# Channel statistics of the product summed in the product stage from a shifted product, and the output projection computed early and kept in SBUF

## The chip, the cores and the metric

The kernel runs on one core of a Trainium2 chip. The metric is device time in microseconds from start to end of one execution; lower is better. The engines are named as in the profile: PE (TensorE matmuls), PEld (its weight loads), DVE (VectorE), ACT (ScalarE), POOL (GpSimd) and SP (SyncE, which here only issues DMAs).

## The reference, cut to what matters

The input is x of shape (1, 384, 384, 128): 147,456 tokens of 128 channels. A triangle-style update is added to x, and a small mixture of experts to that.

```python
act   = layernorm(x)                                  # over channels
left  = mask * (ln(act) @ Wl + bl) * sigmoid(ln(act) @ Wgl + bgl)
right = mask * (ln(act) @ Wr + br) * sigmoid(ln(act) @ Wgr + bgr)
gate  = sigmoid(ln(act) @ Wg + bg)
prod  = einsum('bikc,bjkc->bijc', left, right)        # one 384x384 product per channel c
out   = (layernorm(prod; cg, cb) @ Wo + bo) * gate    # layernorm over the 128 channels
x     = x + out
t     = layernorm(x as tokens)
# per expert (64): softmax over all tokens, top 8 tokens, pooled, two-layer gelu MLP,
# the result weighted and scattered back onto those tokens; x = x + that
```

## The kernel before, in words

Four blocks run one after the other, each with a barrier behind it.

- `prepare` folds layer-norm scales and means into the weights. The weight of the output projection, `wo_c`, has its column means taken out, so a constant over channels added to a token's product does not change the projection.
- `project` (about the first 1,050 us) normalises x, projects it and writes the two gated sides to DRAM. Neither the change nor the prediction touches it.
- `multiply` (the product stage) loops over the 128 channels. Per channel ACT copies the raw sides into a rounded upper part (`hi`, two activations, line 635), DVE takes the rest (`lo`, two subtractions of 1,152 columns with both inputs in SBUF, line 667), PE runs 27 matmuls of 384 columns (lines 699, 701, 703), and three PSUM tiles of 128x384 are copied to SBUF (`prod`, one by ACT at line 640, two by DVE at line 676) and stored to `prod_d` in DRAM. `hi`, `lo` and the PSUM tiles have two buffers each, `prod` has three. POOL has nothing to do here.
- `finish_rows` (the finish stage) loops over 192 pairs of rows. A pair has two halves `h`, and each half has three tiles of 128 tokens. One software step of the loop works on different pairs in different functions; the offsets are constants (TURN, WEIGH, PRODUCT and so on). Per pair:
  - SP loads the product (`load`), x (`load_x`) and the normalised x (`load_normal`), and stores the result (`store`), all in one queue in that order.
  - PE transposes the normalised x (`tokens`, line 922), computes the gate (`gate`, line 937), transposes the product (`product`, line 930) seven pairs ahead, projects it (`outward`, line 944), transposes the normalised result (`tokens1`, line 961) and computes logits (line 968).
  - ACT copies and activates those PSUM tiles (lines 992, 997, 1003, 1013) and takes the exponentials once in four pairs (line 1021).
  - DVE scales the projection and adds the bias in place in PSUM (`bias`, six instructions a pair, line 1064: one input is the PSUM tile, the other `bo_bc` in SBUF), multiplies by the gate (`apply_gate`, two a pair, line 1072: one input is `gates` in SBUF, the other the PSUM tile), takes statistics of the result (`x1_records`, line 1047) and of the transposed product (`product_records`, six a pair, line 1053), and searches the eight largest logits once in four pairs (lines 1082, 1090).
  - POOL adds x (`residual`, two a pair, line 852), normalises (`x1_normalise`, line 861), and once in four pairs turns the collected statistics into scales (`variances` and `scales`, lines 297 to 338, rows of 48 columns).
- `experts` is the short last block.

Each engine takes its instructions in the order of the program and waits on counting semaphores between them.

## Time and profile before

| | |
|---|---|
| median of 3 runs | 2940.11 us |
| lowest, highest | 2937.95, 2941.96 us |
| the profiled execution, its own time | 2946.54 us |
| its span, first to last instruction | 2944.8 us |
| busy in the span: PE, DVE, ACT, POOL | 93%, 85%, 66%, 55% |
| mean granted clock of TensorE | 0.971 of 2.4 GHz |

The profiled execution is one run beside the three; it took 6.4 us more than their median. Busy shares are means over blocks that differ: POOL is idle throughout `multiply` and near 77% busy in `finish_rows`. Durations of matmuls are modelled ends of pipelined work, so distances between starts are the better measure for PE.

### The profile page before, as it was taken

How to read it: one execution, taken by the hardware profiler on the slowest of the kernel's cores; microseconds unless marked ns; L12 is line 12 of the kernel's file. 1: busy time of each engine (PE TensorE's matmuls, PEld its weight loads, DVE VectorE, ACT ScalarE, POOL GpSimd, SP SyncE). 2: the span in 40 equal slices, each digit the busy share in tenths (PEclk: the TensorE clock that was granted, in tenths of full speed). 3: DMA queues.
4: the chain of work that ended last, by engine and by line, in shares of the span. 5: the costliest groups of instructions: out<-in, count | busy, mean ns of one | idle time of the engine just before them, and what ended most of it. 6: DMA issues, size and time to landing. Idle time of an engine off the chain costs nothing. (4 is left out here: it accounts for less than half of the span.)

```text
span 2944.8 us, 76038 instructions
## 1 busy us (share of the span) xinstructions
PE 2745.0 (93%) x17607; PEld 2309.1 (78%) x17607; DVE 2501.7 (85%) x7434; ACT 1955.3 (66%) x4347; POOL 1611.2 (55%) x3823
## 2 busy tenths in 40 slices
PE   6999999999999579999999899999999999999945
PEld 4777777777777479999999888888888888888813
DVE  5999999999999457777777699999999999999943
ACT  4999999999999445555555446666666666666630
POOL 4777777777777200000000068777777777777851
PEclk9999999999999789999999999999999999999957
DMA  4999999999999989999999599999999999999937
GB/s 121 276 317 314 318 324 314 315 314 316 315 318 323 276 340 359 371 361 364 357 354 356 223 328 274 274 266 271 271 269 271 266 270 272 270 270 270 294 132 263
DMA packets 916816, 867.04 MB, mean 294 GB/s; under 512 B 26055, under 2 KB 814029, under 8 KB 904461
## 3 DMA queue, kind: packets, MB, share of 16 engines
q1 hardware_dynamic: 865036, 790.22, 85.9%
q10 hardware_dynamic: 51200, 75.51, 6.8%
q8 instruction: 29, 0.48, 0.1%
q0 software_dynamic: 512, 0.53, 0.1%
q14 instruction: 39, 0.31, 0.0%
HBM read 487.99 MB, written 377.75 MB: 294 GB/s over the span
## 5 line engine op out<-in xcount | busy, mean ns | idle before, releaser
L458 DVE SCALAR_TENSOR_TENSOR stage<-ps_w,mask_T,gates 128x256 f32 (+1 forms) x1152 | 501.9, 479 | 71.0 <-ACT gates L565 56.0
L667 DVE TENSOR_TENSOR lo<-raw,hi 128x1152 fp32r<-128x1152 f32 x256 | 336.2, 1355 | 203.3 <-ACT hi L635 131.9
L526 PE MATMUL ps_w<-w_hi,xT_hi 128*128 128x512 f32 x1152 | 506.3, 440 | 0.4 <-DVE xT_lo L445 0.4
L635 ACT ACTIVATE hi<-raw 128x1152 fp32r (+1 forms) x256 | 304.8, 1241 | 283.8 <-PE ps_p L703 233.6
L527 PE MATMUL ps_w<-w_lo,xT_hi 128*128 128x512 f32 x1152 | 455.5, 395 | 0.0
L528 PE MATMUL ps_w<-w_hi,xT_lo 128*128 128x512 f32 x1152 | 455.3, 395 | 0.0
L565 ACT ACTIVATE gates<-ps_w 128x256 f32<-128x256 f32 x1152 | 403.4, 382 | 75.6 <-PE ps_w L528 57.0
L699 PE MATMUL ps_p<-hi 128*128 128x384 f32 x1152 | 392.5, 341 | 63.4 <-DVE lo L667 59.8
L852 POOL TENSOR_TENSOR x<-branch,x 128x384 f32<-128x384 f32 x384 | 376.9, 1003 | 130.8 <-DVE branch L1072 109.9
L997 ACT ACTIVATE gates<-ps_g 128x384 f32<-128x384 f32 x384 | 189.0, 492 | 349.0 <-PE ps_g L937 347.7
L550 ACT ACTIVATE xn<-xin,small 128x128 f32<-128x128 f32 x960 | 409.1, 490 | 9.9 <-POOL small L493 9.9
L332 POOL TENSOR_TENSOR small<-st 128x48 f32<-128x48 f32 x51 | 17.3, 339 | 711.2 <-DVE st L1053 711.2
L703 PE MATMUL ps_p<-hi,lo 128*128 128x384 f32 x1152 | 386.6, 336 | 0.0
L701 PE MATMUL ps_p<-lo,hi 128*128 128x384 f32 x1152 | 386.3, 335 | 0.0
L937 PEld LDWEIGHTS ps_g<-wg_c,xnT 128*128 128x128 f32 x2304 | 287.1, 191 | 115.9 <-issue 112.3
L937 PE MATMUL ps_g<-wg_c,xnT 128*128 128x128 f32 x2304 | 338.3, 283 | 5.5 <-ACT gates L997 5.2
L1064 DVE SCALAR_TENSOR_TENSOR ps_y<-ps_y,small,bo_bc 128x128 f32<-128x128 f32 x1152 | 314.1, 347 | 17.3 <-issue 14.7
L944 PE MATMUL ps_y<-wo_c,prodT 128*128 128x128 f32 x2304 | 293.6, 277 | 18.4 <-DVE branch L1072 18.4
L944 PEld LDWEIGHTS ps_y<-wo_c,prodT 128*128 128x128 f32 x2304 | 272.2, 192 | 29.8 <-DVE branch L1072 29.6
L526 PEld LDWEIGHTS ps_w<-w_hi,xT_hi 128*128 128x128 f32 x1152 | 217.8, 189 | 97.0 <-issue 60.2
L861 POOL TENSOR_TENSOR x1n<-x,small 128x768 f32<-128x768 f32 x192 | 282.8, 1473 | 0.8 <-POOL small L326 0.4
L699 PEld LDWEIGHTS ps_p<-hi 128*128 128x128 f32 x1152 | 216.8, 188 | 83.4 <-DVE lo L667 63.4
(196 smaller groups left out, 5841.8 us busy)
## 6 DMA issues: line engine op xcount, KB each, us to landing
sides_scratch<-stage SPq DMA_DIRECT2D x144, 1024.0 KB, 7.4
raw<-sides_scratch SPq DMA_DIRECT2D x96, 1536.0 KB, 8.4
xin<-in_x_dram SPq DMA_DIRECT2D x192, 384.0 KB, 5.1
normal_scratch<-xn SPq DMA_DIRECT2D x192, 384.0 KB, 6.8
product_scratch<-prod ACTq DMA_DIRECT2D x128, 576.0 KB, 8.4
prodT<-product_scratch SPq DMA_DIRECT2D x192, 384.0 KB, 4.0
xn<-normal_scratch SPq DMA_DIRECT2D x192, 384.0 KB, 3.5
x<-in_x_dram SPq DMA_DIRECT2D x192, 384.0 KB, 4.7
```

The source lines that it names most:

```text
L458: dve.scalar_tensor_tensor(stage[:, bass.ds(buf, 1), t, :, :, ii // 2, :, ii % 2].rearrange("p b s g c -> p (b s g) c"), ps_w[tile][:, 0:2 ...
L526: pe.matmul(dst[:], hi[:, at], w_hi[:], start=True, stop=False)
L527: pe.matmul(dst[:], hi[:, at], w_lo[:], start=False, stop=False)
L528: pe.matmul(dst[:], lo[:, at], w_hi[:], start=False, stop=True).then_inc(proj_done, 1)
L550: last = act.activation(xn[:, k, t, :], xin[:, k, t * C:(t + 1) * C], ACT.Identity, bias=s[:, 5, at:at + 1], scale=s[:, 3, at:at + 1])
L565: act.activation(gates[:, tile, :], ps_w[tile][:, 2 * C:4 * C], ACT.Sigmoid).then_inc(sig_done, 1)
L699: pe.matmul(ps[k * RT + r][:], hi[k][:, 0, t, at], hi[k][:, 1, t, :], start=(t == 0), stop=False)
L701: pe.matmul(ps[k * RT + r][:], hi[k][:, 0, t, at], lo[k][:, 1, t, :], start=False, stop=False)
L703: last = pe.matmul(ps[k * RT + r][:], lo[k][:, 0, t, at], hi[k][:, 1, t, :], start=False, stop=(t == T - 1))
L852: pool.tensor_tensor(x1[:, k, h, :], branch[:, k % 2, h, :], xin[:, k, h, :], ALU.add).then_inc(x1_done, 1)
L937: last = pe.matmul(ps_g[:, t * C:(t + 1) * C], xnT[pair.k % 2 * 2 + h][:, t * P:(t + 1) * P], wg_c[:], start=True, stop=True)
L944: last = pe.matmul(ps_y[h][:, t * C:(t + 1) * C], prodT[pair.k][:, h, t * P:(t + 1) * P], wo_c[:], start=True, stop=True)
```

## The change

In `multiply` the product is stored less a pivot, which is the product of channel 0 at the same place (`pivot`, in SBUF). As the pivot does not depend on the channel, the variance over channels and the projection by `wo_c` stay what they were. All three PSUM tiles of a channel now go through DVE (a subtraction with the PSUM tile and `pivot` as inputs; no copy by ACT is left). ACT squares the stored tiles (`squares_of`, three activations of 384 columns a channel, from SBUF into two buffers `square`), and POOL adds each square onto `squares` (three additions of 384 columns a channel, both inputs in SBUF). At the end of the stage nine transposes and three scalings turn the sums into the layout of tokens in the same tensor `squares_T`, which stays in SBUF.

In `finish_rows` the transposes of the product and their records on DVE are gone. `outward` moves to the place of `product`, seven pairs ahead; a 129th column in `wo_c` makes it give twice the channel mean, so its moving side has 129 columns. It writes four PSUM tiles, and ACT copies each to `y_all` in SBUF, eight pairs deep (`keep_outward`, two activations of 387 columns a pair). `bias` and `apply_gate` of DVE then work on `y_all`, so both of their tensor inputs are in SBUF. POOL's `variances` takes 24 columns from records in place of 48, and two further operations build the other 24 from the means and `squares_T`. The product has two load buffers in place of eight, x four in place of eight, its store is issued one step later. Some small tensors of `experts` now lie in `squares_T`.

```diff
@@ multiply
-            def copy(ch):
-                act.wait_ge(summed, ch.number(1, RT))
-                after(act, stored[ch.k % DEEP], ch.group(DEEP) * 16)
-                act.activation(prod[:, ch.k % DEEP, 0, :], ps[ch.k % U * RT][:], ACT.Copy).then_inc(copied_a, 1)
+            def squares_of(ch):
+                for r in range(RT):
+                    after(act, added, ch.number(r - 1, RT))
+                    act.activation(square[:, (ch.k * RT + r) % 2], prod[:, ch.k % DEEP, r, :],
+                                   ACT.Square).then_inc(squared, 1)
...
@@ multiply, DVE
-                for r in range(1, RT):
+                for r in range(RT):
                     dve.wait_ge(summed, ch.number(r + 1, RT))
...
-                    last = dve.tensor_copy(prod[:, ch.k % DEEP, r, :], ps[ch.k % U * RT + r][:])
-                last.then_inc(copied_v, 1)
+                        after(dve, squared, ch.number((1 - DEEP) * RT, RT))
+                    last = dve.tensor_tensor(prod[:, ch.k % DEEP, r, :], ps[ch.k % U * RT + r][:], pivot[:, r, :],
+                                             ALU.subtract)
+                last.then_inc(copied, 1)
...
+                for r in range(RT):
+                    pool.wait_ge(squared, ch.number(r + 1, RT))
+                    pool.tensor_tensor(squares[:, r, :], squares[:, r, :], square[:, (ch.k * RT + r) % 2],
+                                       ALU.add).then_inc(added, 1)
+                pool.drain()
...
@@ finish_rows
-    LOAD, PRODUCT, LOAD_X, TURN, WEIGH = 8, 7, 4, 2, 1
+    LOAD, PRODUCT, LOAD_X, TURN, WEIGH = 8, 7, 1, 2, 1
...
-    XN, LOAD_XN = 4, 5
+    XN, LOAD_XN = 4, 4
+    STORE = 2
     X1N = 4
+    PR = 2
+    XR = 4
+    CY = C + 1
...
-        prodT = [sb(f"prodT{n}", [C, 2, N]) for n in range(U)]
-        xin = sb("x3", [P, U, 2, T * C])
+        prodT = [sb(f"prodT{n}", [C, 2, N]) for n in range(PR)]
+        y_all = sb("y3", [P, U, 2, T * CY])
+        xin = sb("x3", [P, XR, 2, T * C])
...
@@ variances, POOL
+                    pool.tensor_tensor(s[:, 0, at], means, means, ALU.mult)
+                    pool.drain()
+                    pool.tensor_tensor(s[:, 1, at].rearrange("p (r t) -> p r t", t=T),
+                                       squares_T[:, :, bass.ds((oldest + skip).number(0, 2), rows)].rearrange("p t r -> p r t"),
+                                       s[:, 0, at].rearrange("p (r t) -> p r t", t=T), ALU.subtract)
+                    pool.drain()
...
@@ PE
-            def product(pair, h):
...
             def outward(pair, h):
-                after(pe, gated, pair.number(h - 1, 2))
+                if h == 0:
+                    pe.wait_ge(prod_in[pair.k % PR], pair.group(PR, 1) * 16)
+                after(pe, y_kept, pair.number(h - 3, 2))
...
-                    for stage, at in ((gate, weigh), (tokens, turn), (product, pair + PRODUCT),
+                    for stage, at in ((gate, weigh), (tokens, turn), (outward, pair + PRODUCT),
                                       (tokens1, back)):
...
@@ ACT
+            def keep_outward(pair, h):
+                act.wait_ge(y_done, pair.number(h + 1, 2))
+                after(act, gated, pair.number(h + 1 - 2 * U, 2))
+                act.activation(y_all[:, held(pair), h, :], ps_y[pair.k % 2 * 2 + h][:], ACT.Copy).then_inc(y_kept, 1)
...
@@ DVE
-            def product_records(pair, h):
...
-                y = ps_y[h]
+                y = y_all[:, held(pair), h]
                 for t in range(T):
-                    last = dve.scalar_tensor_tensor(y[:, t * C:(t + 1) * C], y[:, t * C:(t + 1) * C],
+                    last = dve.scalar_tensor_tensor(y[:, t * CY:t * CY + C], y[:, t * CY:t * CY + C],
                                                     s[:, t:t + 1], bo_bc[:], ALU.mult, ALU.add)
...
-                dve.scalar_tensor_tensor(branch[:, pair.k % 2, h, :], gates[:, pair.k % 2, h, :], 1.0, ps_y[h][:],
+                dve.scalar_tensor_tensor(branch[:, pair.k % 2, h, :].rearrange("p (t c) -> p t c", t=T),
+                                         gates[:, pair.k % 2, h, :].rearrange("p (t c) -> p t c", t=T), 1.0,
+                                         y_all[:, held(pair), h].rearrange("p (t c) -> p t c", t=T)[:, :, 0:C],
                                          ALU.add, ALU.mult).then_inc(gated, 1)
```

The order of DVE in `finish_rows`, from the branch that ends the loop, before the change (a pair is bias, gate, records of the result, records of the product):

```order
L81 COMPARE_AND_BRANCH
L1064 SCALAR_TENSOR_TENSOR ps_y<-ps_y,small,bo_bc 128x128 x6
L1072 SCALAR_TENSOR_TENSOR branch<-gates,ps_y 128x384 x2
L1047 BN_STATS st<-x 128x6 x6
L1053 BN_STATS st<-ps_o 128x6 x6
L1090 MAX_INDEX top_i<-top_v,logits 128x8
```

The same place after the change (`y` is `y_all`, in SBUF):

```order
L81 COMPARE_AND_BRANCH
L1127 SCALAR_TENSOR_TENSOR y<-y,small,bo_bc 128x128 x6
L1135 SCALAR_TENSOR_TENSOR branch<-gates,y 128x384 x2
L1116 BN_STATS st<-x 128x6 x6
L1155 MAX_INDEX top_i<-top_v,logits 128x8
```

The six product records left, and the first eight instructions read `y` where they read `ps_y`.

The order of ACT inside the loop of `multiply`, one channel, before the change:

```order
L635 ACTIVATE hi<-raw 128x1152
L635 ISA
L635 ACTIVATE hi<-raw 128x1152
L645 ISA
L645 DMA product_scratch<-prod 128x3x384
L638 REGISTER_ALU
L640 ACTIVATE prod<-ps_p 128x384
```

and after it:

```order
L644 ACTIVATE hi<-raw 128x1152
L644 ISA
L644 ACTIVATE hi<-raw 128x1152
L654 ISA
L654 DMA product_scratch<-prod 128x3x384
L48 REGISTER_ALU
L649 ACTIVATE square<-prod 128x384 x2
L48 REGISTER_ALU
L649 ACTIVATE square<-prod 128x384
```

One copy left ACT and three squares came; the third stands behind a wait for POOL's addition of the first.

## Rows read from the trace of the kernel before

**Rows 1.** Stretches: start:end, us, busy PE, PEld, DVE, ACT, POOL, PEclk, DMA share, GB/s.

```profile
1720.00:1730.00 10.00, 9.62 (x80) 8.86 (x80) 10.00 (x43) 3.77 (x9) 7.64 (x19) 1.00 1.09 372
2250.00:2500.00 250.00, 244.36 (x1972) 208.75 (x1970) 246.13 (x914) 161.03 (x328) 193.43 (x319) 1.00 0.93 269
2815.00:2840.00 25.00, 17.70 (x57) 7.59 (x56) 4.63 (x7) 11.47 (x22) 10.22 (x18) 0.50 0.00 0
```

**Rows 2.** Single lines: ns min/median/max, first and last start in us.

```profile
L676 DVE COPY prod<-ps_p x256: 544/551/560, 1056.6 to 1678.0; 128x384 f32<-128x384 f32 x128
L852 POOL TENSOR_TENSOR x<-branch,x x384: 991/1003/1016, 1705.2 to 2800.3; 128x384 f32<-128x384 f32 x192
```

**Rows 3.** Timeline of one channel of the product stage, ACT, then DVE.

```profile
1306.66 1.23 ACT L635 ACTIVATE hi<-raw 128x1152 fp32r x1 [2.27 <-PE ps_p L703]
1307.80 1.23 ACT L635 ACTIVATE hi<-raw 128x1152 fp32r x1
1309.65 0.49 ACT L640 ACTIVATE prod<-ps_p 128x384 f32<-128x384 f32 x1 [0.62 <-DMA product_scratch<-prod]
...
1308.37 2.62 DVE L667 TENSOR_TENSOR lo<-raw,hi 128x1152 fp32r<-128x1152 f32 x2 [1.46 <-PE ps_p L703]
```

**Rows 4.** Lines in 1800:2600 of the finish stage: busy us, mean ns, idle before.

```profile
L852 POOL TENSOR_TENSOR x<-branch,x 128x384 f32<-128x384 f32 x274 | 268.9, 1003 | 98.3 <-DVE branch L1072 84.9 <-issue 13.4
L1064 DVE SCALAR_TENSOR_TENSOR ps_y<-ps_y,small,bo_bc 128x128 f32<-128x128 f32 x822 | 224.1, 347 | 12.1 <-issue 10.1
L861 POOL TENSOR_TENSOR x1n<-x,small 128x768 f32<-128x768 f32 x137 | 201.8, 1473 | 0.0
L1053 DVE BATCH_NORM_STATS2 st<-ps_o 128x6 f32<-128x128 f32 x822 | 173.6, 278 | 0.0
L1072 DVE SCALAR_TENSOR_TENSOR branch<-gates,ps_y 128x384 f32<-128x384 f32 x274 | 137.9, 543 | 0.0
```

**Rows 5.** Timeline of POOL's small operations in the finish stage.

```profile
2301.95 0.27 POOL L316 TENSOR_TENSOR small<-small 128x48 f32<-128x48 f32 x1
...
2304.01 0.29 POOL L326 TENSOR_TENSOR small<-small 128x48 f32<-128x48 f32 x1
...
2316.82 0.34 POOL L332 TENSOR_TENSOR small<-st 128x48 f32<-128x48 f32 x1
...
2320.42 0.29 POOL L305 TENSOR_TENSOR small<-small 128x48 f32<-128x48 f32 x1
```

**Rows 6.** Timeline of PE in the finish stage.

```profile
2313.33 0.94 PE L937 MATMUL ps_g<-wg_c,xnT 128*128 128x128 f32 x6
...
2314.43 0.49 PE L930 MATMUL ps_o<-ident,prodT 128*128 128x128 f32 x3
...
2314.76 0.49 PE L961 MATMUL ps_t<-ident,x1n 128*128 128x128 f32 x3
...
2318.97 0.94 PE L937 MATMUL ps_g<-wg_c,xnT 128*128 128x128 f32 x6
```

**Rows 7.** Timeline of the experts block, POOL and DVE.

```profile
2847.07 3.51 POOL L1255 MEMSET spread<- 128x4096 f32 x1
...
2857.26 1.65 POOL L1258 DMA_INDIRECT xg<-out_dram,idx_u  x1 [6.67 <-DVE idx_u L1305]
2859.22 1.57 POOL L1258 DMA_INDIRECT xg<-out_dram,idx_u  x1 [0.30 <-issue]
2861.09 0.89 POOL L1258 DMA_INDIRECT xg<-out_dram,idx_u  x1 [0.30 <-issue]
...
2849.73 0.88 DVE L1288 TENSOR_SCALAR group<-p 64x8 uint32<-64x8 uint32 x1
...
2856.87 1.00 DVE L1298 SCALAR_TENSOR_TENSOR xgn<-place,p8f,mi 64x768 f32<-64x768 f32 x1
...
2858.97 1.01 DVE L1298 SCALAR_TENSOR_TENSOR xgn<-place,p8f,mi 64x768 f32<-64x768 f32 x1
```

**Rows 8.** DMA issues of the page: count, KB each, us to landing.

```profile
prodT<-product_scratch SPq DMA_DIRECT2D x192, 384.0 KB, 4.0
```

More of the change, by code:

```diff
@@ L590, in multiply @@
         prod = sb("prod", [P, DEEP, RT, N])
+        pivot = sb("pivot", [P, RT, N])
+        square = sb("square", [P, 2, N])
+        squares = squares_T
         ps = [pb(f"ps_p{n}", [P, N]) for n in range(U * RT)]
@@ L652, in step @@
                     store(ch - 1)
[L653 to L654 removed]
+                    squares_of(ch - 1)
             steps(act, step, C, BODY, 1, first=2)
@@ L685, in _, with step @@
             steps(dve, step, C, BODY, 1, first=2)
+            dve.wait_ge(turned, RT)
+            for r in range(RT):
+                dve.tensor_scalar(squares_T[:, :, r * P:(r + 1) * P], ps[r][:].rearrange("p (t i) -> p t i", t=T),
+                                  4.0 / C, 4 * LN_EPS, ALU.mult, ALU.add)
+        @block.gpsimd
+        def _(pool):
+            pool.memset(squares[:], 0.0).then_inc(cleared, 1)
+            pool.wait_ge(cleared, 1)
+            def step(ch):
+                if not ch.exists():
+                    return
+                for r in range(RT):
+                    pool.wait_ge(squared, ch.number(r + 1, RT))
+                    pool.tensor_tensor(squares[:, r, :], squares[:, r, :], square[:, (ch.k * RT + r) % 2],
+                                       ALU.add).then_inc(added, 1)
+                pool.drain()
+            steps(pool, step, C, BODY, 0, first=2)
         @block.tensor
@@ L786, in late, with held @@
             return isinstance(pair.q, int) and pair.number() >= LATE
+        def held(pair):
+            return (pair.k + 1) % U
         def columns(step, kind, h):
@@ L829, in step @@
                     load_x(pair + LOAD_X)
-                if (pair - ADD).exists():
-                    store(pair - ADD)
+                if (pair - STORE).exists():
+                    store(pair - STORE)
                 if isinstance(pair.q, int) and HALF - 8 <= pair.number() < HALF - 8 + GR:
@@ L877, in variances @@
                 s = small[:, slot(last)]
-                half_variance(pool, st[:, slot(last)].rearrange("p a u h t s -> p (a u h t) s"), s)
+                half = BATCH * 2 * T
+                half_variance(pool, st[:, slot(last)].rearrange("p u h t s -> p (u h t) s"), s[:, :, half:2 * half])
+                newest = last + PRODUCT
+                oldest = newest - (BATCH - 1)
+                skip, some = 0, BATCH
+                if isinstance(step.q, int):
+                    skip = min(max(0, -oldest.number()), BATCH)
+                    some = min(max(0, HALF - oldest.number()), BATCH)
+                    if some - skip < BATCH:
+                        pool.memset(s[:, 1, 0:half], 1.0).then_inc(one_set, 1)
+                        ones_set[0] += 1
+                        pool.wait_ge(one_set, ones_set[0])
+                if some > skip:
+                    rows = 2 * (some - skip)
+                    first = held(oldest) + skip
+                    means = y_all[:, first:first + some - skip].rearrange("p u h (t c) -> p (u h t) c", t=T)[:, :, C]
+                    at = slice(skip * 2 * T, some * 2 * T)
+                    pool.tensor_tensor(s[:, 0, at], means, means, ALU.mult)
[4 more added lines that the diff above has]
+                    pool.drain()
                 first_root(pool, s[:, 3], s[:, 1], s[:, 0])
@@ L923, in tokens @@
                 last.then_inc(xT_done, 1)
-            def product(pair, h):
-                if h == 0:
-                    pe.wait_ge(prod_in[pair.k], pair.group(U, 1) * 16)
-                after(pe, o_stats, pair.number(h - 1, 2))
-                for t in range(T):
-                    last = pe.transpose(ps_o[h][:, t * C:(t + 1) * C], prodT[pair.k][:, h, t * P:(t + 1) * P], ident[:])
-                last.then_inc(oT_done, 1)
             def gate(pair, h):
@@ L1026, in step @@
                 for h in range(2):
-                    for stage, at in ((gate, weigh), (tokens, turn), (tokens1, back)):
+                    for stage, at in ((gate, weigh), (tokens, turn), (keep_outward, pair + PRODUCT), (tokens1, back)):
                         if at.exists():
@@ L1034, in step @@
                     exponentials(ended)
-            steps(act, step, HALF, U, TURN, first=2, more=8)
+            steps(act, step, HALF, U, PRODUCT, first=2, more=8)
         @block.vector
@@ L1099, in step @@
                             stage(at, h)
-                if (pair + PRODUCT).exists():
-                    for h in range(2):
-                        product_records(pair + PRODUCT, h)
                 ended = pair - SEARCH
@@ L1108, in step, with experts @@
                     places(ended)
-            steps(dve, step, HALF, U, PRODUCT, first=2, more=8)
-def experts(nc, tensors, out_tokens, ident, cand_v, cand_i, exp_sum, w1_a, weight1,
+            steps(dve, step, HALF, U, 0, first=2, more=8)
+def experts(nc, tensors, out_tokens, ident, cand_v, cand_i, exp_sum, w1_a, squares_T, weight1,
             weight2):
```

126 lines of the change are left out of this document (66 added, 60 removed).

## The prediction

> **What bounds the kernel now.** I read the stretches first, because the blocks have different limits, then single lines for the period of each loop, then timelines inside one period.
>
> The product stage runs from 1,051 to 1,678 us. The two DVE copies of a channel start at 1056.6 us for the first and 1678.0 us for the last [rows 2]; 127 channels and one copy (0.5 us) lie between, so a channel takes (621.4 - 0.5) / 127 = 4.89 us. PE, ACT and DVE share it in a chain: PE frees a buffer, ACT makes `hi` in two activations (from 1306.66 to 1307.80 + 1.23 = 1309.03, so 2.37 us), DVE starts the first `lo` 1.71 us after the first `hi` began and takes 2.62 us for both, then PE may start [rows 3]. ACT then has one copy of 0.49 us and is idle before the next `hi` for 1 to 2 us. POOL does nothing.
>
> The finish stage: POOL's two additions a pair run from 1705.2 to 2800.3 us [rows 2], so 192 pairs in about 1,098 us, 5.72 us a pair; in the steady part 274 of them, 137 pairs, fill 800 us, 5.84 us a pair [rows 4]. DVE is busy 246.13 of 250 us, which is 5.75 of the 5.84 us [rows 1]. PE is no less bound: one period with no gap between its groups is 2318.97 - 2313.33 = 5.64 us [rows 6]. So two engines are full, and taking work from one gains nothing unless the other sheds some too.
>
> POOL is the third. In four pairs it has 4 x (1.97 + 1.47) = 13.8 us of additions and normalising (two additions of 1003 ns overlap slightly, and one of 1473 ns) [rows 4], 2316.82 to 2320.71 = 3.9 us for `variances`, 2301.95 to 2304.30 = 2.35 us for `scales` [rows 5], and some 0.4 us for keeping candidates: 20.4 us, 5.1 us a pair. Of this its instructions hold it for 193.43 / 250 x 5.84 = 4.5 us [rows 1]; the rest lies between small operations that depend on each other.
>
> **What the change removes.** In the finish stage DVE loses six records a pair: 173.6 us in 137 pairs, 1.27 us [rows 4], 1.2 net of overlap. DVE's own work becomes 5.75 - 1.2 = 4.55 us. PE loses two groups of three transposes, each 2314.76 - 2314.43 = 0.33 us from start to start [rows 6]: 5.64 - 0.66 = 4.98 us; the 129th column adds under 1% of the twelve projection records, nothing. ACT gains two copies of about 0.49 us: 161.03 / 250 x 5.84 = 3.76 [rows 1] becomes 4.75 us, still below the others. POOL gains two small operations in four pairs, each about 0.27 + 0.14 us of gap [rows 5]; five others halve their columns, which I price at nothing, so that the sum errs upward. 5.1 + 0.8/4 = 5.3 us at most. If nothing else changed, POOL's 5.3 would be the new bound, with the 2% that the present period has over its own: about 5.35 us a pair.
>
> Buffers and queues: the product load now waits for the projection two pairs back, and it stands in SP's queue behind `load_normal` and ahead of `load_x` and `store`. From one projection done to the use of the buffer is one and a half periods, 8 us, against 4.0 us to landing [rows 8]. Hidden. DMA is no limit either: the first pairs moved 372 GB/s, the steady part 269 [rows 1]. ACT's new copy can hold ACT until DVE has gated the pair before, since the slot of `y_all` must be free; PE's projection is then behind ACT. That is a slack of about one pair, so it costs nothing until DVE is late by a period.
>
> **What it adds: POOL and DVE at one port.** Today every large DVE input pair in the finish stage has one side in PSUM, and in the product stage, where `lo` reads two SBUF tensors, POOL is idle. POOL's additions last 991 to 1016 ns all through [rows 2]: nobody disturbs it. The only place where both meet is the short experts block. There the first two indirect DMAs of POOL, which read their indices from SBUF, last 1.65 and 1.57 us, the third 0.89 us. The first began 0.39 us into a DVE operation with two SBUF inputs (2856.87 to 2857.87) and the second 0.25 us into another (2858.97 to 2859.98); the excess, 0.76 and 0.68 us, is about what was left of each, 0.61 and 0.76 [rows 7]. The other way round, a DVE operation on 8 elements lasted 0.88 us and ended at 2850.61, just as POOL's memset ended at 2850.58 [rows 7]. So the two engines exclude each other for whole instructions. The Trainium skill (SBUF — State Buffer, Who interferes with whom) says the same as a rule: a DVE instruction with two SBUF inputs contends with a GpSimd instruction that reads SBUF, and the one that comes second is blocked until the first has finished. The rows show POOL waiting for such a DVE instruction; that DVE waits for a POOL instruction that reads, no row here shows. By the rule both wait and the sum below stands; if only POOL waited it would still have its own work plus DVE's to sit out, so the sum would be nearly the same.
>
> The change makes this the normal state in both stages.
>
> *Product stage.* `lo` (2.62 us) and POOL's three additions (3 x 1.0 us, the price of line 852, the same shape [rows 2]) exclude each other: a channel cannot be under 5.6 us. The three DVE subtractions have one PSUM input and lie beside POOL: 3 x 0.54 us by line 1072 [rows 4]. The order can cost more. The squares come after `hi`; the first addition is ready about 2.9 us after `hi` began, just when the second `lo` is due. If `lo` goes first it ends at 1.71 + 2.62 = 4.33, the addition at 5.33, the third square, which waits for it, at 5.9, and only then ACT starts the next `hi`. So 5.6 to 6.0 us; I take the middle, 5.8: (5.8 - 4.89) x 128 = +116 us (bounds +91 and +142).
>
> *Finish stage.* `bias` is 224.1 / 137 = 1.64 us and `apply_gate` 137.9 / 137 = 1.01 us a pair [rows 4], now with two SBUF inputs: 2.65 us against everything that POOL does. Lower bound: POOL's holding time 4.5 + 0.05 plus 2.65 = 7.2 us, DVE using every gap between small operations. Upper bound: POOL's whole 5.3 plus 2.65, and six bias operations that no longer overlap each other, 347 ns each in place of 257 (1.63 us for six, [rows 4]), +0.54: 8.5 us. DVE's remaining 1.9 us runs beside POOL in either case. Handing over in turns uses some gaps and loses some overlap; I take 7.7, a little under the middle. (7.7 - 5.84) x 192 = +357 us (bounds +261 and +511).
>
> *Ends.* The prologue of the finish stage loads seven pairs through two buffers, and nine transposes, three scalings and the last additions stand between the stages: +5 us.
>
> Sum: 116 + 357 + 5 = +478 us. Against the profiled execution, 2946.5 + 478 = 3,425; it stood 6.4 us over the median of 2940.1, so the median becomes about **3,415 us**. With both bounds low +357, high +658: 3,295 to 3,600, the likeliest case's own range.
>
> **The rivals.**
> 1. *The engines do not exclude each other here* (the two slow indirect DMAs were slow for another reason, such as being the first). Then 5.35 us a pair: (5.35 - 5.84) x 192 = -94, and 0 to +13 us in the product stage, where ACT then has 2.37 + 3 x 0.49 us and one wait of about 0.7 in 4.89. About 2,855 us, faster. Against: two cases with matching remainders, and the return to 0.89 as soon as the long DVE operations end. It decides by one thing: whether POOL's 1003 ns stays 1003 ns beside `bias`.
> 2. *They share the port instead of locking it*, so that about half of the overlap is lost: finish (5.35 + 7.7)/2 = 6.5 us, +127; product stage +50. About 3,120 us.
> 3. *PE's clock falls.* At 7.7 us PE would work 4.98 of each pair, 65%. In 2815:2840, where PE waits for others in each step, the granted clock is 0.50 [rows 1], the level of 1.2 GHz; there it stands idle for 7.3 of 25 us. If that happened all along, 2 x 4.98 = 9.96 us a pair: (9.96 - 5.84) x 192 + 121 = +912, about 3,850 us. Against: at that level PE would be always busy, and the product stage, at 4.7 of 5.8 us, has pauses near 1 us only.
>
> **How the numbers follow.** Chances: locking as summed 0.70; half of it 0.10; none 0.16; clock 0.04. The range 2,950 to 3,600 takes in the first two and leaves out 2 in 10. A measurement of this kernel tells about 0.2% (6 us) from no change. Faster is rival 1, less a tenth in which it comes out even or its gain is eaten in the product stage: 0.15; same 0.02; slower 0.83.
>
> **What the profile after would show.** Right: POOL additions beside `lo` and `bias` with a median well over 1003 ns, or DVE `bias` well over 347 ns; the period of `lo` near 5.8 us and of line 902 (the old 852) near 7.7 us; PE idle about a third in the finish stage, waiting for ACT's copies, which wait for DVE. Wrong: unchanged durations on both engines, which is rival 1; a period of 7.2 or less with DVE waiting for ACT or PE would mean that something else ends last; a granted clock of 0.5 in the finish stage is rival 3. The sum is most fragile in the finish stage, where its bounds are 250 us apart.

## The result, and the profile after

The changed kernel takes **3150.15 us** (median of 4 runs, 3148.88 to 3151.99) against 2941.03 us before (2937.95 to 2943.59): a ratio of 1.0706, interval 1.0689 to 1.0722, so 7.1% or 209 us slower. The direction and the stated range held. The size did not: the sum had +478 us, more than twice of what came. One of the four executions of p_one below ran at a mean granted clock of 0.648 and took 3774.89 us; it is left out of that run's time.

The periods of the two loops (the time from one channel or pair to the next) say where it went. First single lines of the kernel after: DVE's product copies (L689, the old L676) and its `lo`, then POOL's additions of squares, its residual (L902, the old L852), and DVE's bias (L1127, the old L1064). Columns as in [rows 2].

```profile
L689 DVE TENSOR_TENSOR prod<-ps_p,pivot x384: 537/544/558, 1054.0 to 1750.5; 128x384 f32<-128x384 f32 x192
L675 DVE TENSOR_TENSOR lo<-raw,hi x256: 1344/1360/2209, 1047.5 to 1743.3; 128x1152 fp32r<-128x1152 f32 x128
L715 POOL TENSOR_TENSOR squares_T<-squares_T,square x384: 992/1027/2247, 1060.6 to 1754.0; 128x384 f32<-128x384 f32 x192
L902 POOL TENSOR_TENSOR x<-branch,x x384: 987/1047/1322, 1789.9 to 3006.3; 128x384 f32<-128x384 f32 x192
L1127 DVE SCALAR_TENSOR_TENSOR y<-y,small,bo_bc x1152: 322/346/1557, 1779.4 to 3004.2; 128x128 f32<-128x128 f32 x192
```

- Product stage: from the first copy to the last lie 127 channels and two copies more (two thirds of a channel at most; I count 127.67): 696.5 / 127.67 = 5.46 us a channel, against 4.89 [rows 2]. (5.46 - 4.89) x 128 = +73 us.
- Finish stage: 1216.4 / 191.5 = 6.35 us a pair, against 5.72 [rows 2]. 0.63 x 192 = +121 us.
- Between them: from the last copy to the first residual 1789.9 - 1750.5 = 39.4 us, against 1705.2 - 1678.0 = 27.2 [rows 2]: +12 us.

Together +206 of the 209 us. The medians of `lo` and of the bias are those of an undisturbed instruction, but the maxima are not: `lo` reaches 2209 ns where its shortest takes 1344, and the bias 1557 ns where its shortest takes 322. The cost sits in some instructions of each kind, and a median hides it.

In the product stage both engines pay. In 1200:1700 `lo` takes 1671 ns in the mean and an addition 1420; in p_one below, where they do not hinder each other, it is 1351 and 1021. That is 2 x 0.32 = 0.64 us a channel on DVE and 3 x 0.40 = 1.20 on POOL; the period grows by 0.57.

Now who pays in the finish stage. Lines of 2000:2600 after, with columns as in [rows 4]:

```profile
L1127 DVE SCALAR_TENSOR_TENSOR y<-y,small,bo_bc 128x128 f32<-128x128 f32 x557 | 307.8, 617 | 7.8 <-issue 6.6
L902 POOL TENSOR_TENSOR x<-branch,x 128x384 f32<-128x384 f32 x185 | 194.8, 1073 | 69.0 <-DVE branch L1135 48.9 <-issue 19.3
...
L911 POOL TENSOR_TENSOR x1n<-x,small 128x768 f32<-128x768 f32 x92 | 137.8, 1498 | 0.0
...
L1135 DVE SCALAR_TENSOR_TENSOR branch<-gates,y 128x384 f32<-128x384 f32 x186 | 104.7, 601 | 0.0
...
L340 POOL TENSOR_TENSOR small<-small 128x24 f32<-128x24 f32 x24 | 18.1, 753 | 3.5
```

Stretches of the kernel after (columns as in [rows 1]):

```profile
2250.00:2500.00 250.00, 207.89 (x1560) 176.65 (x1560) 246.36 (x590) 171.17 (x375) 198.20 (x310) 0.95 0.82 246
2000.00:2900.00 900.00, 746.96 (x5570) 635.53 (x5568) 887.62 (x2121) 613.20 (x1339) 717.79 (x1115) 0.94 0.81 243
```

In the 900 us of the second row POOL begins 278 residuals, 139 pairs, so the steady period is 6.47 us. DVE's bias costs 307.8 / (557 / 6) = 3.32 us a pair where it cost 1.64 [rows 4], and the gate 104.7 / 93 = 1.13 where it cost 1.01. That is 1.80 us, and 4.55 (DVE's own work without the records) + 1.80 = 6.35 us is nearly all of the period: DVE is busy 887.62 of 900 us. POOL's residual went from 1003 to 1073 ns, its normalising from 1473 to 1498 ns, together +0.17 us a pair. Its small operations lose more in sum: the one of line 340 takes 753 ns in the mean, and 234 in f_psum below. Over all its instructions POOL is busy 717.79 / 139 = 5.16 us a pair, and 510.32 / 112 = 4.56 for the same ones in 2000:2600 of f_psum, so it pays 0.61 us. **DVE pays three times what POOL pays**, and DVE is the engine that is full. What is late next is read from the waits (engine, line waited for, releaser: us, times, longest) in 2000:2900:

```profile
ACT gates L1061 <- DVE branch L1135: 210.0, 114, 2.6
PE ps_g L1001 <- ACT gates L1061: 152.7, 106, 3.1
POOL x L902 <- DVE branch L1135: 74.4, 55, 2.0
```

PE waits for ACT, ACT for DVE, and POOL for DVE too: POOL has time left.

The timeline shows single meetings. DVE, then POOL, of the kernel after (columns as in [rows 3]):

```profile
2502.95 4.41 DVE L1127 SCALAR_TENSOR_TENSOR y<-y,small,bo_bc 128x128 f32<-128x128 f32 x6
...
2516.88 1.78 DVE L1127 SCALAR_TENSOR_TENSOR y<-y,small,bo_bc 128x128 f32<-128x128 f32 x6
```

```profile
2503.58 2.15 POOL L902 TENSOR_TENSOR x<-branch,x 128x384 f32<-128x384 f32 x2 [0.38 <-issue]
2505.69 1.51 POOL L911 TENSOR_TENSOR x1n<-x,small 128x768 f32<-128x768 f32 x1
...
2516.93 0.27 POOL L334 TENSOR_TENSOR small<-st 128x24 f32<-128x24 f32 x1
...
2518.38 1.31 POOL L340 TENSOR_TENSOR small<-small 128x24 f32<-128x24 f32 x1
```

The same six bias instructions take 4.41 us beside two residuals and the normalising, and 1.78 us beside small operations of 24 columns. POOL's turn to wait is the last row: 1.31 us for 24 columns, ending at 2519.69, just behind DVE's two gates (2518.57 to 2519.59).

### The profile page after: what moved, and what is told of

The parts are those of the page before. It is cut to its first block and busy times, and to the rows that moved or that the text cites. A ratio compares the mean times of both kernels' runs of the same rounds, so it can differ in the third digit from the quotient of the medians.

```text
span 3147.9 us, 74742 instructions
## 1 busy us (share of the span) xinstructions
PE 2695.9 (86%) x16464; PEld 2253.7 (72%) x16464; DVE 2751.7 (87%) x6417; ACT 2208.8 (70%) x4987; POOL 2259.8 (72%) x4310
## 5 line engine op out<-in xcount | busy, mean ns | idle before, releaser
L715 POOL TENSOR_TENSOR squares_T<-squares_T,square 128x384 f32<-128x384 f32 x384 | 530.2, 1407 | 202.9 <-ACT square L649 202.9
L1127 DVE SCALAR_TENSOR_TENSOR y<-y,small,bo_bc 128x128 f32<-128x128 f32 x1152 | 634.5, 616 | 34.4 <-ACT y L1066 19.9
L675 DVE TENSOR_TENSOR lo<-raw,hi 128x1152 fp32r<-128x1152 f32 x256 | 412.2, 1651 | 152.4 <-ACT hi L644 141.3
L1001 PEld LDWEIGHTS ps_g<-wg_c,xnT 128*128 128x128 f32 x2304 | 312.3, 206 | 319.1 <-issue 316.6
L1001 PE MATMUL ps_g<-wg_c,xnT 128*128 128x128 f32 x2304 | 361.7, 297 | 204.6 <-ACT gates L1061 204.1
L902 POOL TENSOR_TENSOR x<-branch,x 128x384 f32<-128x384 f32 x384 | 403.9, 1072 | 139.2 <-DVE branch L1135 99.7
L732 PE MATMUL ps_p<-hi 128*128 128x384 f32 x1152 | 400.2, 347 | 117.7 <-DVE lo L675 117.0
L1010 PE MATMUL ps_y<-wo_c,prodT 128*128 128x129 f32 x2304 | 345.7, 290 | 14.4 <-DMA prodT<-product_scratch 14.4
L1010 PEld LDWEIGHTS ps_y<-wo_c,prodT 128*128 128x128 f32 x2304 | 312.5, 206 | 17.5 <-DMA prodT<-product_scratch 17.4
L649 ACT ACTIVATE square<-prod 128x384 f32<-128x384 f32 x384 | 187.2, 522 | 161.8 <-POOL squares_T L715 157.5
```

What stands on the lines that cost most here:

```text
L675: dve.tensor_tensor(lo[ch.k % U][:, side].rearrange("p t (i z) -> p (t i) z", z=2), part(ch, side), hi[ch.k % U][:, side].bitcast(F32).rea ...
L715: pool.tensor_tensor(squares[:, r, :], squares[:, r, :], square[:, (ch.k * RT + r) % 2], ALU.add).then_inc(added, 1)
L732: pe.matmul(ps[k * RT + r][:], hi[k][:, 0, t, at], hi[k][:, 1, t, :], start=(t == 0), stop=False)
L902: pool.tensor_tensor(x1[:, k, h, :], branch[:, k % 2, h, :], xin[:, k % XR, h, :], ALU.add).then_inc(x1_done, 1)
L1001: last = pe.matmul(ps_g[:, t * C:(t + 1) * C], xnT[pair.k % 2 * 2 + h][:, t * P:(t + 1) * P], wg_c[:], start=True, stop=True)
L1010: last = pe.matmul(ps_y[pair.k % 2 * 2 + h][:, t * CY:(t + 1) * CY], prodT[pair.k % PR][:, h, t * P:(t + 1) * P], wo_c[:], start=True, sto ...
```

## The experiments

Each is an edit of the changed kernel, except the two that measure the disputed cost by itself. Ratios are to executions of the kernel before that were made beside each experiment (medians 2941.54 to 2942.81 us). In the expectations, theory L is that DVE and POOL exclude each other for whole instructions when DVE reads two SBUF inputs, and rival C is that the period comes from the coupling of the engines through fewer buffers.

**The second inputs of bias and gate in PSUM** (f_psum). It frees two PSUM tiles by halving `ps_y`, so PE and ACT are tied more closely than after.

```diff
-                    last = dve.scalar_tensor_tensor(y[:, t * CY:t * CY + C], y[:, t * CY:t * CY + C],
-                                                    s[:, t:t + 1], bo_bc[:], ALU.mult, ALU.add)
+                    last = dve.scalar_tensor_tensor(ps_b[h][:, t * C:(t + 1) * C], y[:, t * CY:t * CY + C],
+                                                    s[:, t:t + 1], ps_b[h][:, N:N + C], ALU.mult, ALU.add)
...
-                                         y_all[:, held(pair), h].rearrange("p (t c) -> p t c", t=T)[:, :, 0:C],
+                                         ps_b[h][:, 0:N].rearrange("p (t c) -> p t c", t=T),
```

> The changed kernel, but in the finish stage bias reads its second input from a PSUM copy of bo_bc and writes to PSUM, and the gate reads that: no large DVE instruction there has two SBUF inputs any more. Price: the projection has two PSUM tiles in place of four. Theory L (the two engines exclude each other at the SBUF read port, and DVE, which ends last, pays for it): bias falls from a mean of 616 to about 347 ns, POOL's additions to 1003 ns, the finish stage from 6.35 to 5.35 to 5.6 us a pair, the total from 3150 to about 2980 us. Rival C (the time went into the new coupling of ACT, DVE and SP by fewer buffers): nothing gained, or slower, since there are fewer buffers still: 3150 or more.

Measured: 2935.03 us, ratio to before 0.997 (0.9951 to 0.999), 215 us below the changed kernel and 45 below what theory L expected. The single line of the residual, and lines of 2000:2600:

```profile
L903 POOL TENSOR_TENSOR x<-branch,x x384: 987/1002/1016, 1775.4 to 2787.3; 128x384 f32<-128x384 f32 x192
```

```profile
L903 POOL TENSOR_TENSOR x<-branch,x 128x384 f32<-128x384 f32 x224 | 219.7, 1002 | 27.3 <-issue 22.9
L1131 DVE SCALAR_TENSOR_TENSOR ps_b<-y,small,ps_b 128x128 f32<-128x128 f32 x672 | 183.7, 351 | 69.4 <-POOL small L328 58.0 <-issue 9.5
...
L340 POOL TENSOR_TENSOR small<-small 128x24 f32<-128x24 f32 x28 | 6.6, 234 | 4.1
```

The bias is back at 351 ns mean, POOL's residual at 1002 with a maximum of 1016, and the period is 1011.9 / 191.5 = 5.28 us. Nothing else that the change brought (the load buffers, ACT's copies, the closer PE) costs anything at that period. Now DVE waits for POOL's small operations, and POOL waits for no other engine in this stretch, so POOL is the next bound; PE is nearly full as well, busy 569.01 of the 600 us.

**Only the bias's second input in PSUM, the gate as after** (f_bias). `ps_y` is halved here too.

```diff
-                                                    s[:, t:t + 1], bo_bc[:], ALU.mult, ALU.add)
+                                                    s[:, t:t + 1], ps_b[h][:, N:N + C], ALU.mult, ALU.add)
```

> As f_psum, but only bias is relieved (second input in PSUM, result still in y_all in SBUF); the gate still has two SBUF inputs. Theory L: bias near 347 ns; the gate, alone exposed now, longer than 546 ns in more cases; most of the gain stays, since POOL stands idle or at a new addition while the gate runs: 5.5 to 5.8 us a pair, total 3000 to 3040 us. Rival C: 3150 or more.

Measured: 3051.47 us, ratio 1.0359 (1.0336 to 1.0383); the residuals run from 1786.8 to 2908.2 us, 5.86 us a pair, both a little above the expected 3000 to 3040 us and 5.5 to 5.8. Lines of 2000:2600:

```profile
L903 POOL TENSOR_TENSOR x<-branch,x 128x384 f32<-128x384 f32 x204 | 218.9, 1093 | 24.6 <-issue 20.5
L1138 DVE SCALAR_TENSOR_TENSOR branch<-gates,y 128x384 f32<-128x384 f32 x201 | 199.6, 1031 | 0.0
L912 POOL TENSOR_TENSOR x1n<-x,small 128x768 f32<-128x768 f32 x102 | 165.9, 1627 | 0.0
```

The gates alone still cost 0.58 us over 5.28. The collisions moved: with the bias free, the gate meets POOL and goes from 601 to 1031 ns, and POOL's three large instructions pay 2 x 0.09 + 0.16 = 0.34 us. So the costs of single lines cannot be taken off one by one: with one line freed, POOL's instructions meet another.

**`lo` with one SBUF input** (p_one), which subtracts a tile of zeros in PSUM in place of `hi`; the split of the operands is left out, the lengths stay.

```diff
-                                      hi[ch.k % U][:, side].bitcast(F32).rearrange("p t (i z) -> p (t i) z", z=2),
+                                      still[:].rearrange("p (o i z) -> p o i z", o=1, z=2)
+                                      .broadcast_to([P, T, N // 2, 2]),
```

> The changed kernel, but in the product stage lo subtracts a PSUM tile of zeros instead of hi, so it reads one tensor from SBUF; lo is then raw itself and the product about three times too large, which leaves every instruction as it was. POOL's additions, ACT's squares and all waits are the same. Theory L: lo 1355 ns, additions about 1003 ns, a channel 4.9 to 5.1 us in place of 5.46, the total 3090 us or a little under. Rival C (the wait of the third square for the first addition, and so of the next hi, sets the period): additions still stand between, 5.3 us or more, total 3130 to 3150 us.

Measured: 3071.57 us, ratio 1.0437 (1.0412 to 1.0462), 79 us below the changed kernel; copies from 1053.3 to 1675.2 us, 4.87 us a channel, the period of before. Lines of 1200:1650:

```profile
L724 POOL TENSOR_TENSOR squares_T<-squares_T,square 128x384 f32<-128x384 f32 x277 | 274.9, 1021 | 174.2 <-ACT square L651 174.2
L681 DVE TENSOR_TENSOR lo<-raw,ps_still 128x1152 fp32r<-128x1152 f32 x186 | 243.6, 1351 | 78.6 <-ACT hi L646 50.4 <-PE ps_p L745 28.3
```

The squares, the additions, the third copy on DVE, the pivot and the wait of the third square, all still there, cost nothing where `lo` and the additions do not hinder each other; the whole +73 us of the stage hangs on `lo`'s second input.

**A third square buffer** (p_sq3): ACT need not wait for POOL's addition of the same channel. The pivot is left out to make room, so the plain product is stored.

```diff
-        square = sb("square", [P, 2, N])
+        square = sb("square", [P, 3, N])
...
-                    after(act, added, ch.number(r - 1, RT))
+                    after(act, added, ch.number(r + 1 - 3, RT))
```

> The changed kernel, but the squares have three buffers in place of two, so the third square does not wait for an addition of its own channel; to find the room the shift by the pivot is left out (DVE copies the PSUM tiles, 551 ns each in the kernel before, in place of 544 ns). Theory L: ACT is no longer held up, but lo and the additions still exclude each other: 5.1 to 5.3 us a channel, total 3110 to 3130 us. Rival C: back to 4.9 us a channel, total 3080 us.

Measured: 3122.52 us, ratio 1.0605 (1.0585 to 1.0624); copies from 1052.8 to 1727.8 us, 5.29 us a channel. Waits in 1200:1700, first after, then this kernel:

```profile
ACT square L649 <- POOL squares_T L715: 106.3, 95, 1.9
```

```profile
ACT hi L643 <- PE ps_p L731: 151.1, 95, 2.1
```

ACT's wait for POOL is gone but for 8.4 us in the whole stage, where it was 157.5, and 0.17 of the 0.57 us a channel with it; ACT now waits for PE. The rest stays: `lo` is then 1752 ns mean and the addition 1435. The copy of the plain product takes the same 544 ns (median) as the subtraction did.

**The meeting by itself** (micro). A meeting is one POOL instruction that runs while DVE has instructions with two SBUF inputs to do. One engine alone, then both, with the kernel's shapes; nothing of the reference is computed. The four counts of a phase are DVE instructions of 128 columns with both inputs in SBUF, the same with one in PSUM, DVE subtractions of 1,152 columns, and POOL additions.

```diff
+        phases = ((60, 0, 0, 0), (0, 0, 0, 20), (60, 0, 0, 20), (0, 60, 0, 20), (0, 0, 15, 20))
+        for n, (narrow, single, broad, adds) in enumerate(phases):
```

> Nothing of the reference is computed: five phases behind barriers, with 60 DVE instructions of the form of bias (128 columns) and 20 POOL additions of 384 columns, no semaphore between the two engines. Phase 1: 60 narrow DVE instructions alone, second input in SBUF (about 60 x 0.26 = 16 us). Phase 2: 20 POOL additions alone (about 20 us). Phase 3: both together. Phase 4: both together, DVE's second input in PSUM. Phase 5: 15 DVE subtractions of 1152 columns with two SBUF inputs (15 x 1.28 = 19 us alone) beside 20 additions. If the lock lasts as long as the recorded instructions, phase 3 takes 16 + 20 = 36 us. If a narrow DVE instruction fits into the handover between two additions, POOL still needs little over 20 us, one DVE instruction goes with each addition, and the other 40 follow: 20.5 + 40 x 0.26 = 31 us. Phase 4: both as alone. Phase 5: one for one, 15 x (1.28 + 0.8 to 1.0) + 5 = 36 to 39 us.

Measured: 132.24 us (one execution). Timeline of DVE, then of POOL:

```profile
5.10 15.84 DVE L126 SCALAR_TENSOR_TENSOR res<-y,scale,bo 128x128 f32<-128x128 f32 x60 [0.55 <-PEq L139]
41.05 30.58 DVE L126 SCALAR_TENSOR_TENSOR res<-y,scale,bo 128x128 f32<-128x128 f32 x60 [20.12 <-PEq L148]
72.15 15.59 DVE L126 SCALAR_TENSOR_TENSOR res<-y,scale,psum_bo 128x128 f32<-128x128 f32 x60 [0.52 <-PEq L148]
91.73 31.12 DVE L131 TENSOR_TENSOR res<-y,bo 128x1152 f32<-128x1152 f32 x15 [3.99 <-PEq L148]
```

```profile
21.52 19.03 POOL L136 TENSOR_TENSOR sums<-a,b 128x384 f32<-128x384 f32 x20 [21.08 <-PEq L148]
41.03 19.95 POOL L136 TENSOR_TENSOR sums<-a,b 128x384 f32<-128x384 f32 x20 [0.48 <-ACTq L148]
72.14 19.09 POOL L136 TENSOR_TENSOR sums<-a,b 128x384 f32<-128x384 f32 x20 [11.15 <-ACTq L148]
91.71 35.78 POOL L136 TENSOR_TENSOR sums<-a,b 128x384 f32<-128x384 f32 x20 [0.48 <-ACTq L148]
```

Beside POOL's 20 additions of 384 columns, DVE's 60 instructions of 128 columns take 30.58 us in place of 15.84: (30.58 - 15.84) / 20 = **0.74 us a meeting**. POOL takes 19.95 in place of 19.03: **0.046 us a meeting**. The engines alternate, one instruction each: between 41 and 46 us POOL begins six and DVE five, and 19.95 us for 20 turns plus 40 x 0.264 us for the rest give the 30.5 us. With the second input in PSUM (15.59 and 19.09) nothing is lost on either side. Beside DVE instructions of 1,152 columns, `lo`'s width, both lose: 31.12 / 15 = 2.07 us for one DVE instruction and one addition. These DVE instructions were not run alone; in the kernel before two `lo` take 2.62 us [rows 3].

**The same with smaller POOL instructions** (micro2; the fifth number of a phase is the width, 0 a memset): 48 columns alone and beside DVE, 128 columns alone and beside, and last a memset, which reads nothing. Nothing of the reference is computed.

```diff
+        phases = ((0, 0, 0, 20, 48), (60, 0, 0, 20, 48), (0, 0, 0, 20, 128), (60, 0, 0, 20, 128), (60, 0, 0, 20, 0))
```

> Nothing of the reference is computed: phases behind barriers as in micro, 60 narrow DVE instructions (128 columns, two SBUF inputs, 15.8 us alone there) beside 20 of POOL. Phase 1: 20 POOL additions of 48 columns alone. Phase 2: those beside DVE. Phase 3 and 4: 20 additions of 128 columns alone, and beside DVE. Phase 5: DVE beside 20 POOL memsets of 384 columns, which write only. If the exclusion is one for one with a handover that swallows short ones, DVE loses in phases 2 and 4 about POOL's own time less 0.26 us a meeting (for 128 columns 0.2 us each, 4 us in all) and POOL almost nothing; in phase 5 nobody loses anything. If any POOL instruction excludes DVE, phase 5 shows a loss too.

Measured: 77.2 us (one execution). DVE beside 48 columns, beside 128 columns and beside memsets:

```profile
10.54 16.45 DVE L126 SCALAR_TENSOR_TENSOR res<-y,scale,bo 128x128 f32<-128x128 f32 x60 [5.99 <-PEq L151]
36.24 19.83 DVE L126 SCALAR_TENSOR_TENSOR res<-y,scale,bo 128x128 f32<-128x128 f32 x60 [9.26 <-PEq L151]
56.59 15.84 DVE L126 SCALAR_TENSOR_TENSOR res<-y,scale,bo 128x128 f32<-128x128 f32 x60 [0.52 <-PEq L151]
```

POOL with 48 columns alone and beside DVE, then with 128:

```profile
5.14 4.88 POOL L137 TENSOR_TENSOR sums<-a,b 128x48 f32<-128x48 f32 x20 [4.70 <-PEq L151]
10.51 5.82 POOL L137 TENSOR_TENSOR sums<-a,b 128x48 f32<-128x48 f32 x20 [0.48 <-ACTq L151]
27.49 8.24 POOL L137 TENSOR_TENSOR sums<-a,b 128x128 f32<-128x128 f32 x20 [11.16 <-DVEq L151]
36.22 9.20 POOL L137 TENSOR_TENSOR sums<-a,b 128x128 f32<-128x128 f32 x20 [0.49 <-ACTq L151]
```

Against 15.84 alone (in micro): 0.03 us a meeting with 48 columns, 0.20 with 128, nothing with a memset. POOL loses (5.82 - 4.88) / 20 and (9.20 - 8.24) / 20, again 0.05 us, in both. So a small operation of POOL costs DVE next to nothing; a large one costs its length less that of the DVE instruction that takes its turn (0.95 + 0.05 - 0.26 = 0.74).

**POOL's time cut, with POOL not the last** (f_half): it normalises only the first half of a pair; the second keeps a constant, so the logits of half of the tokens are left out.

```diff
-                                   .broadcast_to([P, 2 * T, C]), ALU.mult).then_inc(x1n_done, 1)
+                                   .broadcast_to([P, T, C]), ALU.mult).then_inc(x1n_done, 1)
```

> The changed kernel, but POOL normalises only the first half of each pair (384 columns instead of 768; the other half holds a constant, so the logits of half of the tokens are wrong). POOL's work falls by about 0.7 us a pair, and it is not the engine that ends last. If DVE pays for POOL's time that falls beside bias and gate, the finish stage falls by a good part of that, to 5.8 to 6.0 us a pair, total 3045 to 3090 us. If the period is set by the coupling of ACT, DVE and PE through buffers, it stays at 6.35 us, 3150 us.

Measured: 3037.68 us, ratio 1.0319 (1.0302 to 1.0337), just under the expected range. Single line of the residual and two of the lines in 2000:2600:

```profile
L904 POOL TENSOR_TENSOR x<-branch,x x384: 986/1039/1254, 1791.0 to 2899.6; 128x384 f32<-128x384 f32 x192
```

```profile
L1129 DVE SCALAR_TENSOR_TENSOR y<-y,small,bo_bc 128x128 f32<-128x128 f32 x612 | 286.4, 532 | 8.6 <-ACT y L1068 5.5 <-issue 1.6
...
L913 POOL TENSOR_TENSOR x1n<-x,small 128x384 f32<-128x384 f32 x102 | 88.1, 864 | 0.0
```

POOL's normalising is 0.63 us shorter (864 for 1498 ns), and the period 1108.6 / 191.5 = 5.79 us is 0.56 shorter, though POOL waited for DVE before. DVE had been paying for POOL's time: its bias fell by 6 x 0.085 = 0.51 us a pair.

**The residual in pieces of 128 columns** (f_split).

```diff
-                pool.tensor_tensor(x1[:, k, h, :], branch[:, k % 2, h, :], xin[:, k % XR, h, :],
-                                   ALU.add).then_inc(x1_done, 1)
+                for t in range(T):
+                    at = slice(t * C, (t + 1) * C)
+                    last = pool.tensor_tensor(x1[:, k, h, at], branch[:, k % 2, h, at], xin[:, k % XR, h, at],
+                                              ALU.add)
+                last.then_inc(x1_done, 1)
```

> The changed kernel, but POOL adds x in six instructions of 128 columns a pair instead of two of 384 (about 0.46 us each, so POOL's own work rises from 5.3 to about 6.0 us a pair). If what DVE loses is one POOL instruction for each of its own that meets one, bias waits for shorter pieces and the finish stage goes to 5.9 to 6.3 us a pair, 3070 to 3150 us in total. If DVE loses POOL's time however it is cut (as my prediction summed it), it gets slower by what POOL's work grew, 6.9 us a pair, 3250 us.

Measured: 3224.96 us, ratio 1.0957 (1.094 to 1.0975), slower by 75 us than the changed kernel. Single line of the gate, then the stretch 2000:2600 and two of its lines:

```profile
L1138 DVE SCALAR_TENSOR_TENSOR branch<-gates,y x384: 540/801/1822, 1779.8 to 3074.3; 128x384 f32<-128x384 f32 x192
```

```profile
2000.00:2600.00 600.00, 484.55 (x3522) 405.15 (x3521) 563.84 (x1340) 395.32 (x847) 529.63 (x1053) 0.94 0.74 230
```

```profile
L1130 DVE SCALAR_TENSOR_TENSOR y<-y,small,bo_bc 128x128 f32<-128x128 f32 x527 | 236.4, 513 | 25.5 <-POOL small L328 18.2 <-ACT y L1069 3.8 <-issue 2.2
...
L1138 DVE SCALAR_TENSOR_TENSOR branch<-gates,y 128x384 f32<-128x384 f32 x175 | 157.4, 928 | 9.9 <-POOL x L904 9.9
```

The period is 1294.5 / 191.5 = 6.76 us, and my expectation missed; the time lies nearer to its other case, 6.9 us and 3250. I had counted that DVE slips between the pieces, and forgot that three pieces hold POOL 3 x 0.517 = 1.55 us where one instruction held it 1.07. The lines show how the time divides. Six pieces a pair are 88 pairs in these 600 us. DVE is busy 563.84 / 88 = 6.41 us a pair, as in the changed kernel (887.62 / 139 = 6.39): its bias fell from 617 to 513 ns, but its gate rose from 601 to 928. What grew is DVE's idle time, 36.2 / 88 = 0.41 us a pair where it was 12.4 / 139 = 0.09, and 28.1 of the 36.2 us end with POOL. So cutting POOL's instruction gained DVE nothing, and POOL, busy 529.63 / 88 = 6.0 us a pair, now holds DVE up.

**The two cures together** (both_sq3: f_psum and p_sq3; both_wide: f_psum, no pivot, and one square and one addition of 1,152 columns a channel). Both store the plain product.

```diff
-                for r in range(RT):
-                    pool.wait_ge(squared, ch.number(r + 1, RT))
-                    pool.tensor_tensor(squares[:, r, :], squares[:, r, :], square[:, (ch.k * RT + r) % 2],
-                                       ALU.add).then_inc(added, 1)
+                flat = squares[:].rearrange("p r n -> p (r n)")
+                pool.wait_ge(squared, ch.number(1))
+                pool.tensor_tensor(flat, flat, square[:], ALU.add).then_inc(added, 1)
```

> f_psum and p_sq3 together (no two SBUF inputs in the finish stage; three square buffers and no pivot in the product stage). The two act in different stages, so the gains add: 2935 - 28 = 2907 us, 1.2% under the kernel before, by theory L. If the finish stage had gained from its wait on the product stage, less.

> f_psum, no pivot, and in the product stage one square and one addition of 1152 columns a channel instead of three of 384 (one buffer). POOL's addition is about 2.7 us in one piece and ACT saves 0.3 us. By the rule of whole instructions lo waits once for a long piece instead of twice for a short one: 5.0 to 5.4 us a channel, total 2885 to 2925 us. If single handovers cost nothing, no difference from both_sq3.

Measured: both_sq3 2920.95 us, ratio 0.9925 (0.9911 to 0.9938), with 5.28 us in both loops, 14 us above the expectation. both_wide **2891.3 us** (2886.7 to 2892.18), ratio 0.9825 (0.981 to 0.984): 1.7% under the kernel before, clear of the noise but a small gain. Its single lines of the copies and of the residual, and its stretch in the product stage:

```profile
L684 DVE COPY prod<-ps_p x384: 535/542/558, 1049.3 to 1690.9; 128x384 f32<-128x384 f32 x192
L896 POOL TENSOR_TENSOR x<-branch,x x384: 992/1002/1017, 1727.6 to 2742.9; 128x384 f32<-128x384 f32 x192
```

```profile
1200.00:1600.00 400.00, 394.52 (x2151) 369.72 (x2150) 344.18 (x397) 274.40 (x239) 288.42 (x81) 1.00 0.95 352
```

A channel takes 641.6 / 127.67 = 5.03 us: `lo` takes 1502 ns in the mean where it takes 1754 in both_sq3 (1200:1600 in both), and PE is nearly full again (394.52 of 400 us). A pair takes 5.30. Against before that is +18 in the product stage, -80 in the finish stage and, from 1690.9 to 1727.6, +10 between: -52, measured -51. Without the pivot the variance is a difference of sums of unshifted squares.

## Why the prediction was right in kind and wrong in size

**Where the time would go: right.** The two engines exclude each other when DVE reads two SBUF inputs; both stages pay, and apart from 12 us between them nothing else does. f_psum takes out the meeting of one stage and all of its loss, p_one that of the other. The Trainium skill (SBUF — State Buffer, Who interferes with whom) has this rule, and that a DVE instruction with at most one SBUF input, outside DVE's 2-port modes, does not contend; f_psum and the fourth phase of micro (15.59 us) agree. That DVE waits for POOL, which no row of before showed for a POOL instruction that reads, is shown: 0.74 us a meeting. One of the prediction's readings is not borne out: it took the slow DVE operation on 8 elements beside POOL's memset as the same exclusion, but in micro2 memsets cost DVE's two-input instructions nothing. Why that operation took 0.88 us is not shown.

**"Lower bound: POOL's holding time 4.5 + 0.05 plus 2.65 = 7.2 us": this step failed.** It was no bound; the steady period is 6.47 us. The step charged all of DVE's 2.65 us to POOL's queue, as if POOL stood still for the whole of each such DVE instruction, its small operations too. In the kernel POOL's time rose by 0.61 us a pair, not 2.65, and POOL had time left. micro and micro2 show why: handing over to a DVE instruction of 128 columns costs POOL 0.046 us, not DVE's 0.26, and POOL's operations of 48 columns cost DVE 0.03 us each. DVE, not POOL, ends last. Its own work is 4.55 us, and what it pays are mainly POOL's three large instructions, 2 x 0.985 + 1.47 = 3.44 us a pair, as far as they do not lie beside DVE's remaining 1.9 us. An estimate by these rows, made after the runs: 4.55 + 3.44 - 1.9 = 6.1 us. The other 0.4 us of the 6.47 are not shown one by one. The taken 7.7 gave +357 us; the term measures +121. The upper bound's extra 0.54 us for bias instructions that no longer overlap did not show either: the six of them beside small operations take 1.78 us.

**"A channel cannot be under 5.6 us": failed too.** A DVE instruction of `lo`'s width and an addition alternate in 2.07 us (micro), where the sum has 1.31 + 1.0 = 2.31, and POOL's addition is 0.95 us from start to start. Two such and one addition alone are 2 x 2.07 + 0.95 = 5.09 us, an estimate of the floor. Measured is 5.46; the order that the prediction named, the third square behind the first addition, is 0.17 of it (p_sq3), and 0.20 stays unexplained. +116 us was taken, +73 measured.

**Ends.** +5 us taken, +12 measured. In the prologue PE waits 14.4 us for product loads through the two buffers (8.2 us for product loads before); the rest was not taken apart.

**The range** held by luck. The likeliest case's own range was 3,295 to 3,600 us, and 3150 lies below it, in the part that was added for rival 2, whose mechanism is not what happened.

**The rivals.** Rival 1 (no exclusion, 5.35 us a pair, about 2,855 us) fell, but its price is what stays without the meetings: 5.28 us in f_psum, with POOL as the bound that it named. Rival 2 (the port shared, 6.5 us and about 3,120 us) had the size nearly right, by a mechanism that is wrong: in micro the engines take turns by whole instructions. Rival 3 fell: the granted clock in the finish stage is 0.94 to 0.95 of 2.4 GHz. It was 1.00 before [rows 1] and is 1.00 in 2000:2600 of f_psum, so it did sink a little; but PE is busy 83% and waits for ACT and DVE, and no run here shows a cost of that.

**Prices of the work itself.** Within a few per cent, as f_psum shows in 2000:2600: DVE 516.32 / 112 = 4.61 us for 4.55, POOL 600 / 112 = 5.36 for 5.3, and nothing for the load buffers in the steady part. The signs to look for were partly off. POOL's additions do not have "a median well over 1003 ns" but 1047, and the bias, forecast "well over 347 ns", has 346 as its median and 617 as its mean: a median hides the cost. PE was to be idle about a third of the finish stage, and is idle 17%.

## What to carry to other kernels

When an engine pair excludes each other, do not add up all that both do: count the meetings of large instructions. Here each cost the engine with the short instructions the longer one's length less its own, and the other engine next to nothing. Then ask which of the two ends last, and whether moving one operand to PSUM removes the meeting. Read the maximum and the mean of such lines beside the median, and before cutting an instruction into pieces, price what the pieces cost their own engine.

## What the runs showed of the hardware that was not expected

- The exclusion is lopsided. DVE instructions of 128 columns lose 0.74 us to an addition of 384 columns, 0.20 to one of 128 and 0.03 to one of 48; POOL loses 0.046 to 0.048 us in each case. POOL loses when DVE's instruction is wide: (35.78 - 19.03) / 15 = 1.12 us beside 1,152 columns, and in the kernel 24 columns took 1.31 us beside the gates of 384.
- With instructions waiting on both sides the two alternated in micro, one instruction each, so a narrow DVE instruction behind a wide POOL one gets one turn per POOL instruction.
- A memset of 384 columns by POOL cost DVE nothing (15.84 us in both cases).
- Taking DVE's bias out of the meetings moved them to the gate (601 to 1031 ns) and to POOL (f_bias).
